# Rebuilding the first phase of a fused attention and feed-forward kernel, and moving one small scaling from VectorE to GpSimd

**Trace summary.** How to read it: one execution, slowest core, us unless ns; L and a number is a source line. 1 busy time by engine, 2 the same in 40 slices (tenths; PEclk the granted TensorE clock), 3 DMA queues, 4 the chain that set the end, 5 groups by cost and what they waited for, 6 DMA issues and landing times.

```text
span 3028.5 us, 40635 instructions; the slowest of 8 cores (3022.4 to 3028.5 us)
## 1 busy us (share of the span) xinstructions
PE 2908.2 (96%) x14608; PEld 1363.7 (45%) x14608; DVE 1059.3 (35%) x2364; ACT 505.7 (17%) x1014; POOL 210.6 (7%) x368
## 2 busy tenths in 40 slices
PE   2899999999988999999999999999999999999997
PEld 1445454554443444444444444444444444444443
DVE  3545555555556554111111111111222222211333
ACT  2323333333333112000000000000000000000001
POOL 1100000000000001000000000000111111000111
PEclk9899999999999999999999999999999999999998
DMA  7232211211243456434343417655565564424665
GB/s 186 96 68 53 51 41 39 52 41 24 55 81 131 176 179 161 83 70 84 70 84 70 84 36 129 121 104 119 106 152 126 127 150 98 84 50 83 125 125 153
DMA packets 69072, 292.85 MB, mean 97 GB/s; under 512 B 6800, under 2 KB 22544, under 8 KB 45200
## 3 DMA queue, kind: packets, MB, share of 16 engines
q0 software_dynamic: 28944, 172.50, 32.5%
q1 hardware_dynamic: 39936, 117.75, 12.0%
HBM read 412.91 MB, written 49.81 MB: 153 GB/s over the span
## 4 chain that ended last, share of the span: by engine, by line
PE 87%; DVE 4%; DMA 4%; issue 2%; ACT 1%; POOL 1%; DVEq 0%; ACTq 0%; POOLq 0%; SPq 0%
PE bank L431 40%; PE bank L544 17%; PE bank L358 11%; PE bank L390 7%; PE bank L371 7%; DMA RB<-r2sp 2%; DMA XB<-x 2%; PE bank L450 1%; PE bank L489 1%; DVE nmax L756 1%; ACT P L964 1%; DMA WD<-wd 1%; DVE bst L589 1%; ACT N L686 1%; PE bank L333 1%
## 5 line engine op out<-in xcount | busy, mean ns | idle before, releaser
L431 PE MATMUL bank<-X,WGU 128*128 128x512 bf16 x5632 | 1216.4, 379 | 0.0
L431 PEld LDWEIGHTS bank<-X,WGU 128*128 128x128 bf16 x5632 | 550.9, 98 | 663.6
L358 PE MATMUL bank<-xnT,WQK 128*128 128x512 bf16 x2048 | 471.9, 379 | 7.8 <-DVE xnT L666 7.7
L544 PE MATMUL bank<-WD,HB 128*128 128x512 bf16 x1568 | 339.6, 379 | 0.0
L1003 ACT ACTIVATE SI<-bank,cf 128x512 f32<-128x512 f32 x176 | 121.0, 688 | 1081.4 <-PE bank L431 1081.4
L358 PEld LDWEIGHTS bank<-xnT,WQK 128*128 128x128 bf16 x2048 | 198.2, 98 | 224.7 <-issue 8.6
L714 DVE SCALAR_TENSOR_TENSOR HB<-bank,cf,SI 128x512 bf16<-128x512 f32 x112 | 84.1, 751 | 605.4 <-PE bank L431 605.4
L371 PE MATMUL bank<-WV,xnT 128*128 128x512 bf16 x1024 | 237.9, 384 | 0.0
L544 PEld LDWEIGHTS bank<-WD,HB 128*128 128x128 bf16 x1568 | 153.4, 98 | 185.0
L390 PE MATMUL bank<-WO,AB 128*128 128x512 bf16 x960 | 220.2, 381 | 2.3 <-DVE Y L630 2.2
L700 DVE TENSOR_SCALAR WD<-WD 128x2048 bf16<-128x2048 bf16 x88 | 60.6, 699 | 415.5 <-DMA WD<-wd 415.5
(11 more groups left out here) (89 smaller groups left out, 1732.5 us busy)
## 6 DMA issues: line engine op xcount, KB each, us to landing
WGU<-wgu POOLq DMA_DIRECT2D x88, 1024.0 KB, 9.1
WD<-wd POOLq DMA_DIRECT2D x88, 512.0 KB, 6.1
XB<-x SPq DMA_DIRECT2D x16, 1024.0 KB, 6.7
WQK<-wqk POOLq DMA_DIRECT2D x16, 1024.0 KB, 9.5
XO<-x SPq DMA_DIRECT2D x16, 1024.0 KB, 5.0
r2sp<-Y SPq DMA_DIRECT2D x16, 1024.0 KB, 5.0
WV<-wv POOLq DMA_DIRECT2D x4, 2048.0 KB, 16.8
WO<-wo POOLq DMA_DIRECT2D x4, 2048.0 KB, 22.1
```

Of the source, the lines that this page charges most:

```text
L358: ins = t.matmul(bank[:, :], w, xnT[:, m * T + b * 512:m * T + (b + 1) * 512], start=start, stop=stop)
L431: ins = t.matmul(bank[:, :], w, xv[:, t0:t0 + 4, m * 128:(m + 1) * 128], start=m == 0, stop=m == 15)
L544: ins = t.matmul(B[DBANK[ti]][:, :], H(hb)[:, ti * 128:(ti + 1) * 128], WD[wd_slot(p, e, k)][:, j * 512:(j + 1) * 512], start=hb == 0, sto ...
```

**Old kernel.**

| what | value |
|---|---|
| time, median of 3 runs | 3030.11 us (3029.02 to 3032.06) |
| the profiled execution: its own time, its span | 3030.09 us, 3028.5 us |
| granted TensorE clock by core | 0.992 to 0.994 |
| busy share of the span: PE, DVE, ACT, POOL | 96%, 35%, 17%, 7% |
| 0 to 40 us: PE busy, DMA share | 0.00 us of 40; 0.90, then 0.98 |
| 40 to 180 us: PE busy | 109.65 us of 140 |
| 180 to 660 us: PE busy | 480.00 us of 480 |
| 820 to 960 us: PE busy, DVE busy | 116.94 us of 140, 85.26 us |
| PG scaling on VectorE, up to 960 us | 251 instructions, 225 ns each |

**Computes.**

```python
# x: (8, 2048, 2048) f32; 16 heads of 128; window 256; 16 global tokens g; HID = 5632
xn  = (x - mean(x)) * rsqrt(var(x) + 1e-5) * ln_scale + ln_bias
xg  = concat([g, xn], axis=1)
Q, K, V = xg @ Wq.T, xg @ Wk.T, xg @ Wv.T                # in 16 heads
attn = softmax(Q K^T / sqrt(128) + mask)                 # last 256 tokens, and the 16 global ones
y   = layernorm(x + (attn @ V) @ Wo.T + x)
out = layernorm(y + ffn(y))       # silu gate * up, then down; int weights, (w - 128) * scale
```

**Modification.** Phase A is rebuilt. The first four tiles of x are loaded ahead of all weights, each in two halves, into four buffers; the weights of head 0 and of value group 0 come after them as f32 through SyncE's queue, 1 MB at a time, and are turned into bf16 by VectorE, ScalarE and GpSimd. Each of the first four tiles is transposed as soon as it is normalized, into all eight banks. Tiles 1 and 2 are followed by 30 and 18 extra transposes into columns that the next tile overwrites. The first four value chains run side by side, in four pieces, as each quarter of the weights arrives. From tile 4 on, work goes tile by tile: transposes of the next tile, then the value chain of this one, and q and k after every fourth. The evictions of transposes are now 8 of 128x128 on VectorE and 8 on ScalarE per tile. In attention, the PG scaling goes to GpSimd, which then takes part in every step.

```diff
+def first_phase():
+    seq = [("t", 4)]
+    for tt in range(4, NT):
+        if tt + 1 < NT:
+            seq.append(("t", tt + 1))
+        seq.append(("v", 0, tt))
+        if tt % 4 == 3:
+            seq += [("q", 0, tt // 4), ("k", 0, tt // 4)]
+    return seq + [("kg", 0), ("vg", 0)]
+TR_ACT = (2, 5, 7)
+def tr_banks(tt):
+    return ((6, 7), (2, 3), (4, 5))[(tt - 4) % 3]
+def xb_of(tt):
+    return tt % 4 if tt < 8 else (tt - 8) % 3
...
+    def pe_tr_first(t, tt):
+        t.wait_ge(nm_done.h, nm_done.of(tt))
...
+        for c in range(16):
+            ins = t.transpose(Bh[c // 2][:, (c % 2) * 512 + tt * 128:(c % 2) * 512 + (tt + 1) * 128],
+                              N1[tt][:, c * 128:(c + 1) * 128], ident)
...
+        for j in range((0, 30, 18, 0)[tt]):
+            c = j % 16
+            t.transpose(Bh[c // 2][:, (c % 2) * 512 + (tt + 1) * 128:(c % 2) * 512 + (tt + 2) * 128],
+                        N1[tt][:, c * 128:(c + 1) * 128], ident)
+    def pe_first_values(t):
+        for p in range(4):
+            cast = S["cast_s" if p % 2 else "cast_v"]
+            t.wait_ge(cast.h, cast.of(("v", p)))
+            for kt in range(4):
+                for m in range(4 * p, 4 * p + 4):
+                    ins = t.matmul(B[2 + kt][:, :], xnT[:, m * T + kt * 128:m * T + (kt + 1) * 128],
+                                   WV[:, m * 512:(m + 1) * 512], start=m == 0, stop=m == 15)
...
     def pe(t):
-        for j in range(8):
-            pe_transpose_pair(t, 0, j)
-        for b in range(4):
-            for ci, ch in enumerate(A_CHAINS[b]):
-                pe_piece(t, ch, 0, 16)
-                if b < 3:
-                    for j in A_TR[ci]:
-                        pe_transpose_pair(t, b + 1, j)
+        for tt in range(4):
+            pe_tr_first(t, tt)
+        pe_piece(t, ("q", 0, 0), 0, 16)
+        pe_piece(t, ("k", 0, 0), 0, 16)
+        pe_first_values(t)
+        for item in A_SEQ:
+            if item[0] == "t":
+                pe_tr(t, item[1])
+            else:
+                pe_piece(t, item, 0, 16)
...
+    def v_tr(v, tt):
+        v.wait_ge(tr_done.h, tr_done.of((tt, 0)))
+        for c in range(8):
+            ins = v.tensor_scalar(xnT[:, c * T + tt * 128:c * T + (tt + 1) * 128],
+                                  Bh[tr_banks(tt)[0]][:, c * 128:(c + 1) * 128],
+                                  lnw[:, c:c + 1], lnb[:, c:c + 1], ALU.mult, ALU.add)
+        tr_v.inc(ins, tt)
+    def s_tr(a, tt):
+        a.wait_ge(tr_done.h, tr_done.of((tt, 1)))
+        for c in range(8, 16):
+            ins = a.activation(xnT[:, c * T + tt * 128:c * T + (tt + 1) * 128],
+                               Bh[tr_banks(tt)[1]][:, (c - 8) * 128:(c - 7) * 128], AF.Identity,
+                               scale=lnw[:, c:c + 1], bias=lnb[:, c:c + 1])
+        tr_s.inc(ins, tt)
+    def ws_cast(eng, i):
+        s = S["ws_ld%d" % (i % 4)]
+        eng.wait_ge(s.h, s.of(i))
+        if i < 2:
+            return WQK[0][:, i * D:(i + 1) * D], WS[i % 4][:, :], "qk"[i]
+        return WV[:, (i - 2) * D:(i - 1) * D], WS[i % 4][:, :], ("v", i - 2)
...
             if i >= 3:
-                v.wait_ge(t_done.h, t_done.of(max(i - 3, 4 * gr - 5)))
...
-            v.tensor_scalar(P2[i % 3][:, lo:272], P[i % 3][:, lo:272], rinv[i % 2][:, :], None, ALU.mult)
-            sc_done.inc(v.tensor_scalar(PG[gr % 2][:, u * 32:u * 32 + G], P[i % 3][:, 128:128 + G],
-                                        rinv[i % 2][:, :], None, ALU.mult), i)
+                v.wait_ge(t_done.h, t_done.of(i - 3))
+            sc_done.inc(v.tensor_scalar(P2[i % 3][:, lo:272], P[i % 3][:, lo:272], rinv[i % 4][:, :], None,
+                                        ALU.mult), i)
...
+        for item in A_SEQ:
+            if item[0] == "t":
+                v_tr(v, item[1])
+                if item[1] + 3 < NT:
+                    v_x_stats(v, item[1] + 3)
...
+        s_cast(a, 3)
+        s_cast(a, 5)
+        s_norm(a, 4)
+        s_norm(a, 5)
+        for item in A_SEQ:
+            if item[0] == "t":
+                s_tr(a, item[1])
+                if item[1] + 2 < NT:
+                    s_norm(a, item[1] + 2)
...
+        for s in range(N_O + 2):
+            if s % 16 == 0 and s < 240:
+                g_head(g, s // 16)
+            if 0 <= s - 1 < NU:
+                i = s - 1
+                gr, u = divmod(i, 4)
+                g.wait_ge(rc_done.h, rc_done.of(i))
+                if gr >= 2:
+                    g.wait_ge(t_done.h, t_done.of(4 * gr - 5))
+                pg_done.inc(g.tensor_scalar(PG[gr % 2][:, u * 32:u * 32 + G], P[i % 3][:, 128:128 + G],
+                                            rinv[i % 4][:, :], None, ALU.mult), i)
...
+        sp_x(s, 2)
+        sp_x(s, 3)
+        for i in range(4):
+            sp_ws(s, i)
+        sp_x(s, 4)
+        sp_ws(s, 4)
+        sp_ws(s, 5)
+        c.inc(s.dma_start(out=maskm[:, :], in_=cm_in[:, :]), "mask", 16)
+        for tt in range(5, NT):
+            sp_x(s, tt)
```

More of the change, by code:

```diff
@@ L142 @@
 END_AT = {c: s for s, e in enumerate(ENDED) for c in e}
[L143 to L148, removed]
+def first_phase():
[7 more added lines that the diff above has]
+    return seq + [("kg", 0), ("vg", 0)]
+A_FIRST = [("q", 0, 0), ("k", 0, 0)] + [("v", 0, j) for j in range(4)]
+A_SEQ = first_phase()
+ORDER_A = A_FIRST + [c for c in A_SEQ if c[0] != "t"]
+ORDER = list(ORDER_A)
 for st in STEPS:
@@ L152 @@
             ORDER.append(c)
-N_A = sum(len(b) for b in A_CHAINS)
+N_A = len(ORDER_A)
 BANK_OF, BEFORE, last = {}, {}, {}
 for i, c in enumerate(ORDER):
-    BANK_OF[c] = (0, 1, 4)[(i - N_A) % 3] if i >= N_A and c[0] != "o" else ORDER.index(c) % 2
-    BEFORE[c] = last.get(BANK_OF[c])
+    if i < 6:
+        BANK_OF[c] = i
+    elif i >= N_A and c[0] != "o":
+        BANK_OF[c] = (0, 1, 4)[(i - N_A) % 3]
+    else:
+        BANK_OF[c] = i % 2
+    BEFORE[c] = last.get(BANK_OF[c]) if i >= 6 else None
     last[BANK_OF[c]] = c
 LAST4 = last[4]
-TR_ACT = (2, 5)
+TR_ACT = (2, 5, 7)
[3 more added lines that the diff above has]
+    return tt % 4 if tt < 8 else (tt - 8) % 3
+X_USER = {tt: max([u for u in range(tt) if xb_of(u) == xb_of(tt)], default=None) for tt in range(NT)}
 AB_OF = (0, 1, 2, 0, 1, 2, 1, 2)
@@ L229, in build_nc @@
     WV = sb("WV", 136, ND * 512, BF16)
-    XB = [sb("XB%d" % i, 160 + 8 * i, D, F32) for i in range(3)]
+    XB = [sb("XB%d" % i, (160, 168, 176, 128)[i], D, F32) for i in range(4)]
+    WS = [sb("WS%d" % i, 81 + 8 * i, D, F32) for i in range(4)]
     N1 = [sb("N1_%d" % i, (184, 188, 196, 200)[i], D, BF16) for i in range(4)]
@@ L274, in build_nc @@
     rsum = [small("rsum%d" % i, 1, F32) for i in range(4)]
-    rinv = [small("rinv%d" % i, 1, F32) for i in range(2)]
+    rinv = [small("rinv%d" % i, 1, F32) for i in range(4)]
     bst3 = sb("bst3", 206, 8 * 24, F32)
@@ L317, in units @@
         return s if s < NU else None
[L320 to L335, removed]
+    def pe_tr_first(t, tt):
+        t.wait_ge(nm_done.h, nm_done.of(tt))
+        if tt == 0:
+            t.wait_ge(S["c_ld"].h, S["c_ld"].of("all"))
+        for c in range(16):
+            ins = t.transpose(Bh[c // 2][:, (c % 2) * 512 + tt * 128:(c % 2) * 512 + (tt + 1) * 128],
+                              N1[tt][:, c * 128:(c + 1) * 128], ident)
+            if tt == 3 and c % 2 == 1:
+                tr_done.inc(ins, ("b", c // 2))
+            elif c == 15:
+                tr_done.inc(ins, tt)
+        for j in range((0, 30, 18, 0)[tt]):
+            c = j % 16
+            t.transpose(Bh[c // 2][:, (c % 2) * 512 + (tt + 1) * 128:(c % 2) * 512 + (tt + 2) * 128],
+                        N1[tt][:, c * 128:(c + 1) * 128], ident)
@@ new lines, in pe_tr @@
+    def pe_tr(t, tt):
+        t.wait_ge(nm_done.h, nm_done.of(tt))
+        if tt == 4:
+            t.wait_ge(tr_v.h, tr_v.of(("b", 6)))
+            t.wait_ge(tr_s.h, tr_s.of(("b", 7)))
+        elif tt == 5:
+            evicted(t, ("v", 0, 0))
+            evicted(t, ("v", 0, 1))
+        elif tt == 6:
+            evicted(t, ("v", 0, 2))
+            evicted(t, ("v", 0, 3))
+        else:
+            t.wait_ge(tr_v.h, tr_v.of(tt - 3))
+            t.wait_ge(tr_s.h, tr_s.of(tt - 3))
+        for c in range(16):
+            ins = t.transpose(Bh[tr_banks(tt)[c // 8]][:, (c % 8) * 128:(c % 8 + 1) * 128],
+                              N1[tt % 4][:, c * 128:(c + 1) * 128], ident)
+            if c % 8 == 7:
+                tr_done.inc(ins, (tt, c // 8))
@@ new lines, in pe_first_values @@
+    def pe_first_values(t):
[6 more added lines that the diff above has]
+                                   WV[:, m * 512:(m + 1) * 512], start=m == 0, stop=m == 15)
+                if p == 3:
+                    chain.inc(ins, ("v", 0, kt))
@@ L351, in pe_piece @@
                 h, b = ch[1], ch[2]
-                if m == 0:
+                if m == 0 and h > 0:
                     t.wait_ge(S["wqk_ld%d" % (h % 2)].h, S["wqk_ld%d" % (h % 2)].of(h))
```

(165 more changed lines are left out.)

35 lines of the change are left out of this document (19 added, 16 removed).

**Estimate beforehand.** The prediction took phase A to be bound by loads and the load-to-normalized-tile chain holding TensorE, and the last heads by VectorE and ScalarE. 3030 - 44 (phase A) - 4 (scaling) = 2982 us, range 2968 to 2998 us.

**Outcome.** The kernel now needs 1.5% less time.

The changed kernel takes 2985.61 us (median of four; lowest 2984.57), the kernel before 3030.35 us beside it: the ratio is 0.9851, with a 95% interval of 0.9832 to 0.987. That is 44.7 us less.

What follows compares the result with a forecast made beforehand.

Steps and rivals of the forecast that it cites:

- the chain from a load to a normalized tile: Phase A: loads and this chain hold TensorE, which starts at 46.72 us; the phase ends at 181.0 us before the change.
- The sum for the phase: Phase A after the change: 50 us, then 78 us of TensorE work and 9 us idle, ending near 137 us.
- the first block's end: Phase A, first four tiles: with the last cast and value piece, they finish near 50 us.
- TensorE's work after it: Phase A after the first four tiles: value, q and k chains, 192 transposes and global chains take 78 us.
- bubbles: Phase A: 9 us of TensorE idle time added, because short evictions nearly fill ScalarE and VectorE.
- about 5 us of work in a tile: Phase A: ScalarE and VectorE each have this much in a tile of some 6 us, with 16 short evictions.
- five tiles of x: Phase A start: the first four tiles need these plus 6 MB of f32 weights, 11.5 MB loaded in all.
- its old end: Phase A before the change: it ends with the global value chain at 181.0 us; the gain is 44 us.
- the predicted rate of 324 GB/s: Phase A loads: at this rate 11.5 MB takes an estimated 36 us, perhaps 45 us with eight cores loading.
- The step that failed: Phase A: extra transposes lie in waits, cost nothing visible and give the first chains a higher clock; no time given.
- The scaling: Attention, last heads: PG holds 5.9 us of the chain; moving it to GpSimd gains 4 us, as other waits follow.
- the predicted way to the other side: Attention: GpSimd answers late, 256 units wait some 0.25 us each, costing 64 us: 3046 us; chance of slower 0.04.

**Why the prediction was right, and where a step of it failed.**

Measured were 2985.6 us, where 2982 us with a range of 2968 to 2998 us was predicted. Against the kernel before the ratio is 0.9851 (0.9832 to 0.987).

**The main cause.** TensorE had waits in the first phase and now has few. The phase ended at 179.65 us in the mean of the cores, and ends at 137.12 us. Two changes make the 42.5 us, and they nearly add up: with the weights loaded the old way, the new tile-by-tile schedule (with the first value chains in pieces, the extra transposes and the fourth buffer of x) ended the phase at 153.06 us, 26.6 us sooner; with the old block schedule, loading the first tiles of x ahead of the weights alone ended it at 164.21 us, 15.4 us sooner. 26.6 + 15.4 = 42.0. The larger part is the schedule. The prediction named both, the loads and the chain from a load to a normalized tile, but did not split the gain between them.

**Why the schedule gains.** It gains in two places. The first is ahead of the first q chain, 6.7 us: the last tile of the first block is normalized at almost the same time, but only its own 16 transposes are then left, where a block had all 64. First before, then tile by tile with the old weight loads (timeline of TensorE):

```profile
46.72 5.33 PE L333 MATMUL bank<-cb,N 128*128 128x128 bf16 x64 [46.72 <-ACT N L686]
54.33 7.07 PE L358 MATMUL bank<-xnT,WQK 128*128 128x512 bf16 x32 [2.29 <-DVE xnT L666]
46.26 1.05 PE L357 MATMUL bank<-cb,N 128*128 128x128 bf16 x16 [1.17 <-ACT N L776]
47.78 0.59 PE L423 MATMUL bank<-xnT,WQK 128*128 128x512 bf16 x2 [0.47 <-DVE xnT L744]
```

The second is behind it, some 20 us. In blocks of four tiles TensorE waited 15.4 us for normalized tiles and 7.7 us for evictions of transposes between 54 and 181 us; tile by tile, with the same weight loads, all its waits from the first q chain to the end of the phase are 5.3 us. It also ran its matmuls in less time, 101.3 us instead of 105.3 us for the same 610, since in blocks a wait was followed by matmuls at half clock: after a wait of 5.3 us the granted clock was 0.50 (1.2 GHz) from 73 to 77 us. The waits came little from late loads of x: five buffers instead of three gained 4.4 us. Normalizing a block early as well gained 8.0 us in all and turned the wait for tiles into 8.1 us of waiting for the eviction of q. The remaining 18.6 us came with going tile by tile: 6.8 us of it are the earlier first q chain, and how the rest divides among the transposes, the ring of normalized tiles and the shorter evictions was not taken apart.

**The sum for the phase was right to within a microsecond of its end, 137 us, in part by luck.** It put the first block's end near 50 us (51.8 us on the slowest core), TensorE's work after it at 78 us (79.1 us busy) and bubbles, idle time of TensorE, at 9 us (85.9 - 79.1 = 6.8 us): two terms were too small and one too large by about as much. It also put ScalarE and VectorE at about 5 us of work in a tile, and they had 5.1 and 4.8 us in the mean of the twelve tiles. Busy time by window, after:

```profile
51.80:81.10 29.30, 23.69 (x162) 12.35 (x160) 27.49 (x73) 28.21 (x51) 7.31 (x21) 0.94 0.56 155
81.10:137.70 56.60, 55.43 (x354) 28.71 (x355) 29.70 (x84) 33.29 (x68) 5.73 (x16) 1.00 0.31 87
```

In the first window ScalarE (the fourth busy time) has 28.21 of 29.30 us and TensorE stands for 5.6 us; in the second TensorE stands for 1.2 us. Most of TensorE's waits end at ScalarE, as predicted:

```profile
PE bank L383 <- ACT V L725: 2.9, 1, 2.9
PE bank L424 <- ACT V L725: 2.6, 2, 2.0
```

But the first and longest, up to 55.61 us, is not ScalarE's load of work. ScalarE had itself been idle for 5.30 us, until the sixth tile of x could be normalized ahead of this eviction, and VectorE for 4.57 us, until that tile had landed:

```profile
48.37 2.47 DVE L737 BATCH_NORM_STATS2 bst<-XB 128x6 f32<-128x512 f32 x4 [4.57 <-DMA XB<-x]
52.89 2.09 ACT L777 ACTIVATE N<-XB,nmr,rstd 128x2048 bf16<-128x2048 f32 x1 [5.30 <-POOL nmr L1143]
```

The tile's load was issued only at 30.91 us, behind the last of the weights in SyncE's queue, and took 17.36 us. The prediction counted five tiles of x ahead of the first block's end and no wait for the sixth. The gain of the phase was mis-sized only because its old end was taken from the slowest core, 181.0 us, where the mean is 179.65: 44 us predicted, 42.5 measured.

**The loads.** At the predicted rate of 324 GB/s the first 11.5 MB would have been in by 36 us, or perhaps 45 us with eight cores loading. The cast of the last quarter of the value weights began at 43.35 us, as soon as it had landed, so the second figure was the better one. DMA moved 207 GB/s up to 7.28 us and 317 GB/s from there to 43.35 us: the rate was nearly right, and the start was missing.

**The step that failed: the extra transposes.** The prediction said that their gain is a higher clock in the first chains. In the changed kernel the granted clock is 0.50, the lower level of 1.2 GHz, from 30 to 32 us, in the first q chain, in spite of them, and the first two chains took 8.5 us in the mean of the cores with them and 8.4 us without. With the extra transposes left out the phase ended at 137.84 us instead of 137.12, and the ratios overlap (0.9866 with 0.9841 to 0.9892 against 0.9851). Without them the transposes of tile 3 ran at half speed, and the value pieces took 15.92 us instead of 13.98; but such slow pieces, 16.20 us, came with the extra transposes in place as well, when the scaling was put back on VectorE. What was right is that they cost nothing visible. What they gave is the full clock in the transposes of tile 3, 1.05 us instead of 1.87, and nothing that can be measured in the time of the phase.

**The scaling.** The chain of waits in the last heads gave PG, the scaling of the global columns, 5.9 us, and the prediction counted 4 us of them. With the scaling put back on VectorE the stretch of attention took 779.37 us instead of 775.05, 4.3 us more; before against after gives 3.3 us. Five kernels with the scaling on VectorE take 778.3 to 779.4 us there, three with it on GpSimd 775.0 to 775.2. GpSimd's 368 ns did not come late, so the predicted way to the other side, a wait in each of the 256 units and 3046 us, did not happen. The size is explained by one step: the instruction of 225 ns held up its successor by 0.11 us, and 0.05 us of that came back, as Exp starts that much later behind the maximum. From one Exp to the next the median of the last heads fell from 2.34 to 2.29 us, and an estimated 50 to 60 such steps in 140 us make some 3 us of it.

**Where the gain went.** 42.5 + 3.3 = 45.8 us, and the mean span of the cores fell by 45.2 us: all but 0.6 us was kept through the feed-forward part, where TensorE was busy over 99% of the time before and after. The time of the slowest core fell by 44.7 us, where 48 us were predicted: the phase was 1.5 us and the scaling 0.7 us over.

**What to carry to other kernels.**

When an engine works in blocks, look at what the first instruction of a block waits for: if a whole batch must be ready and its preparation shares in-order engines with the evictions of the last batch, going tile by tile took most of the wait away here, while more buffers shortened it a little and an earlier place for the preparation moved it to another engine's queue. Take an instruction's worth on the chain from the distance between its neighbours' starts, not from its duration. Filler work for the clock has to be tried with and without, and the chains behind it timed by the spacing of their instructions: here they were no faster for it.

**What the runs showed of the hardware.**

The clock rows were not expected. In the changed kernel TensorE's granted clock fell to 0.50 (1.2 GHz) at about 29 us, after idle times of 1.92 us before the transposes of tile 3 and 0.47 us before the first q chain, and it was back at 1.00 (2.4 GHz) at 34 us. The weight loads in the timeline of after give the spacing at the lower level:

```profile
30.52 0.15 PEld L424 LDWEIGHTS bank<-xnT,WQK 128*128 128x128 bf16 x1 [0.28 <-issue]
30.94 0.15 PEld L424 LDWEIGHTS bank<-xnT,WQK 128*128 128x128 bf16 x1 [0.28 <-issue]
```

That is 0.42 us from one matmul of 512 columns to the next, where the 64 matmuls of the value pieces took 13.98 us, 0.218 us each. The Trainium skill, TensorE: Matmul & The Clock Gate, section "Wait — 56ns, not 53.3ns?", puts back-to-back matmuls of 512 columns at 426.7 ns cold and 215.7 ns warm; the trace agrees.

Without the extra transposes all eight cores showed a mean granted clock of 0.89 to 0.91 from 34 to 53 us, and 0.81 in the middle of it on the slowest, where matmuls of 512 columns follow each other at 0.26 us from 39.7 to 50.2 us; in the changed kernel all eight showed 1.00 there, and seven of them 0.66 to 0.74 from 29 to 34 us. The clock column gives 1.00 up to 36 us in the run without them, although 16 transposes took 1.86 us there and 1.05 us at full speed and matmuls of the first q chain were 0.42 us apart, so the first stretches are better read from durations. The 0.81 is not tied to the extra transposes: with the scaling back on VectorE and the extra transposes in place, the four cores of one die took 15.85 to 16.27 us for the value pieces, and the other four 13.98 us. What sets it was not tried.
